# First expert layer transposed in three f16 terms, weights split by GpSimd

### Which function is being tuned?

```python
scores = jnp.einsum('bach,baCh->bacC', k, q)
masked = jnp.where(causal, scores, jnp.float32(-MASK_VAL))
attn = jax.nn.softmax(masked / np.float32(np.sqrt(D_HEAD)), axis=-1)
z = jnp.einsum('bacC,baCh->bach', attn, v)
out = jnp.einsum('aeh,bach->bce', W_O, z)
...
logits = xf @ gate_w + gate_b
top_l, top_i = jax.lax.top_k(logits, K)
gates = jax.nn.softmax(top_l, axis=-1)
...
buf = jnp.zeros((E, C, D), x.dtype).at[fe, pos].set(xf[tok], mode='drop')
h = jax.nn.gelu(jnp.einsum('ecd,edh->ech', buf, w1) + b1[:, None, :], approximate=False)
y = jnp.einsum('ech,ehd->ecd', h, w2) + b2[:, None, :]
rows = y[fe, jnp.minimum(pos, C - 1)] * (fg * valid.astype(x.dtype))[:, None]
out = jnp.zeros_like(xf).at[tok].add(rows)
...
x = x + s * g
```

### What does the change do?

The first layer is computed with its output transposed, so that the hidden layer lies on partitions as the second layer needs it, and `hidT` is gone. Its operands are now f16 halves: the weights are split into a high and a low half by GpSimd (a copy and a subtraction over 1024 columns a unit), the tokens by ScalarE and VectorE while they leave PSUM, and three products (high by high, high by low, low by high) are added up. The order of the hidden columns is permuted by the host so that the second layer's weights lie in whole rows; weights and biases come in one transfer each. The low half of the attention weights moves from VectorE to GpSimd for all pairs after the second. The first two tokens of a batch of units are transposed in one use (`toks`), and the small uses of the second, middle and last pairs stand at other steps.

```diff
@@ -55,6 +55,8 @@
 ROWS = S // P
 E, CAP, HID, K = 64, 64, 512, 3
 HB = HID // P
+W1_ROW = 2 * HID + 2 * HB
+W2_ROW = 2 * HID + D
 EPS = 1e-5
 MASKED = 1e10 / 8
 SCALE = -1.0 / 8
@@ -89,14 +91,13 @@
 
 
 MIDDLE = {
-    1: [("rsum", 1, 1)], 2: [("pv", 1, 1)], 4: [("out", 1, 1), ("hidT", 0)], 5: [("q", 1, 0), ("q", 1, 1)],
-    7: [("down", 0), ("hidT", 1)], 8: [("tok", 0)], 9: [("tok", 1), ("down", 1), ("hidT", 2)],
-    10: [("hidT", 3)], 11: [("k", 1, 0), ("k", 1, 1)], 12: [("down", 2), ("down", 3)],
-    13: [("hidT", 4), ("v", 1, 0)], 14: [("rsum", 0, 0), ("up", 0)], 15: [("pv", 0, 0)],
-    16: [("out", 0, 0), ("v", 1, 1)], 17: [("rsum", 0, 1)], 19: [("tok", 2), ("up", 1)], 20: [("down", 4)],
-    21: [("q", 0, 0), ("q", 0, 1)], 23: [("k", 0, 0), ("pv", 0, 1)], 25: [("tok", 3), ("up", 2), ("out", 0, 1)],
-    26: [("rsum", 1, 0), ("k", 0, 1)], 27: [("pv", 1, 0)], 28: [("up", 3)], 29: [("tok", 4), ("v", 0, 0)],
-    30: [("up", 4)], 31: [("out", 1, 0), ("v", 0, 1)],
+    1: [("rsum", 1, 1), ("toks", 0)], 3: [("pv", 1, 1)], 4: [("out", 1, 1)], 5: [("q", 1, 0), ("q", 1, 1)],
+    7: [("down", 0), ("v", 1, 0)], 9: [("down", 1)], 11: [("k", 1, 0), ("k", 1, 1)], 12: [("down", 2), ("down", 3)],
+    13: [("v", 1, 1)], 14: [("up", 0), ("rsum", 0, 0)], 15: [("tok", 2), ("pv", 0, 0)], 16: [("out", 0, 0)],
+    17: [("rsum", 0, 1)], 19: [("up", 1), ("tok", 3)], 21: [("down", 4), ("q", 0, 0), ("q", 0, 1)],
+    23: [("k", 0, 0), ("pv", 0, 1)], 24: [("up", 2)], 25: [("out", 0, 1), ("rsum", 1, 0)], 26: [("k", 0, 1)],
+    27: [("pv", 1, 0), ("tok", 4)], 28: [("up", 3)], 29: [("v", 0, 0)], 30: [("up", 4)],
+    31: [("out", 1, 0), ("v", 0, 1)],
 }
 
 FIRST = {
@@ -108,21 +109,21 @@
 }
 
 SECOND = {
-    1: [("rsum", 1, 1)], 2: [("pv", 1, 1)], 4: [("out", 1, 1)], 5: [("q", 1, 0), ("q", 1, 1)],
-    11: [("k", 1, 0), ("k", 1, 1)], 13: [("v", 1, 0)], 14: [("rsum", 0, 0)], 15: [("pv", 0, 0)],
-    16: [("out", 0, 0), ("v", 1, 1)], 17: [("rsum", 0, 1)], 18: [("tok", 0)], 19: [("tok", 1), ("up", 0)],
-    20: [("tok", 2), ("up", 1)], 21: [("q", 0, 0), ("q", 0, 1)], 22: [("up", 2)], 23: [("k", 0, 0), ("pv", 0, 1)],
-    25: [("tok", 3), ("out", 0, 1)], 26: [("rsum", 1, 0), ("k", 0, 1)], 27: [("pv", 1, 0)], 28: [("up", 3)],
-    29: [("tok", 4), ("v", 0, 0)], 30: [("up", 4)], 31: [("out", 1, 0), ("v", 0, 1)],
+    1: [("rsum", 1, 1)], 2: [("q", 1, 0)], 4: [("q", 1, 1), ("pv", 1, 1)], 8: [("out", 1, 1)], 10: [("k", 1, 0)],
+    11: [("k", 1, 1), ("v", 1, 0)], 12: [("rsum", 0, 0)], 15: [("pv", 0, 0)], 16: [("v", 1, 1)], 17: [("toks", 0)],
+    18: [("out", 0, 0), ("rsum", 0, 1)], 19: [("up", 0), ("tok", 2)], 20: [("up", 1)],
+    21: [("q", 0, 0), ("q", 0, 1)], 23: [("k", 0, 0), ("pv", 0, 1)], 25: [("up", 2)], 26: [("tok", 3), ("k", 0, 1)],
+    27: [("rsum", 1, 0), ("out", 0, 1)], 28: [("up", 3)], 29: [("tok", 4), ("v", 0, 0)],
+    30: [("up", 4), ("pv", 1, 0)], 31: [("v", 0, 1), ("out", 1, 0)],
 }
 
 FINAL = {
-    1: [("tok", 5), ("q", 1, 0), ("rsum", 1, 1)], 3: [("tok", 6), ("pv", 1, 1), ("hidT", 0)], 4: [("up", 5)],
-    5: [("hidT", 1)], 6: [("down", 0), ("q", 1, 1), ("k", 1, 0)], 7: [("down", 1), ("hidT", 2), ("hidT", 3)],
-    8: [("down", 2), ("hidT", 4)], 9: [("out", 1, 1), ("down", 3), ("up", 6)],
-    10: [("down", 4), ("hidT", 5), ("hidT", 6)], 11: [("down", 5), ("down", 6), ("k", 1, 1)], 12: [("v", 1, 0)],
-    14: [("rsum", 0, 0)], 15: [("pv", 0, 0)], 19: [("rsum", 0, 1)], 21: [("v", 1, 1)], 23: [("pv", 0, 1)],
-    25: [("out", 0, 0)], 27: [("rsum", 1, 0)], 30: [("pv", 1, 0)], 31: [("out", 1, 0), ("out", 0, 1)],
+    1: [("toks", 5), ("rsum", 1, 1)], 3: [("pv", 1, 1), ("down", 0)], 4: [("q", 1, 0), ("down", 1)],
+    6: [("up", 5), ("down", 2), ("q", 1, 1)], 7: [("down", 3)],
+    8: [("up", 6), ("down", 4), ("out", 1, 1), ("down", 5)], 9: [("down", 6)], 11: [("k", 1, 0)], 12: [("k", 1, 1)],
+    13: [("v", 1, 0), ("rsum", 0, 0)], 15: [("pv", 0, 0)], 16: [("v", 1, 1)], 19: [("rsum", 0, 1)],
+    22: [("out", 0, 0)], 23: [("pv", 0, 1)], 26: [("out", 0, 1)], 27: [("rsum", 1, 0)], 28: [("pv", 1, 0)],
+    31: [("out", 1, 0)],
 }
 
 
@@ -142,6 +143,7 @@
 CHUNK = chunk_plan()
 PLAN = {kind: misc_plan(kind) for kind in KINDS}
 CHUNKS = len(CHUNK)
+TOK_ORDER = {("toks", 0): 0, ("tok", 2): 1, ("tok", 3): 2, ("tok", 4): 3, ("toks", 5): 0}
 USES = {kind: len(PLAN[kind][1]) for kind in KINDS}
 FIRST_MID = 2
 MIDS = LAST - FIRST_MID
@@ -150,7 +152,7 @@
 BEFORE["last"] = BEFORE["mid"] + MIDS * USES["mid"]
 BEFORE["end"] = BEFORE["last"] + USES["last"]
 assert CHUNKS % 2 == USES["mid"] % 2 == 0
-GELUS = {"mid": {2: range(MID_FFN)}, "last": {2: range(MID_FFN), 9: (5, 6)}}
+GELUS = {"mid": {2: range(MID_FFN)}, "last": {2: range(MID_FFN), 7: (5, 6)}}
 
 ENDING = {("last", 22): [("sum", 0)], ("last", 29): [("sum", 1)],
           ("end", 1): [("sum", 2), ("finish", 0), ("finish", 1)], ("end", 2): [("finish", 2)],
...
@@ -220,13 +222,11 @@
         z_sb = sb("z_sb", [P, 2, W4])
 
         tok = sb("tok", [P, 3, D])
-        w1_sb = sb("w1_sb", [P, 3, 2, HID])
-        b1_sb = sb("b1_sb", [P, 3, HID])
-        w2_sb = sb("w2_sb", [P, MID_FFN, 2, HB, D])
-        b2_sb = sb("b2_sb", [P, MID_FFN, D])
-        tokT = sb("tokT", [P, 2, P])
+        w1_sb = sb("w1_sb", [P, 3, W1_ROW])
+        w1_hl = sb("w1_hl", [P, 2, 2, 2 * HID], F16)
+        w2_sb = sb("w2_sb", [P, MID_FFN, W2_ROW])
+        tokT_hl = sb("tokT_hl", [P, 2, 2, P], F16)
         hid = sb("hid", [P, MID_FFN, HID])
-        hidT = sb("hidT", [P, 2, HB, P])
         y_sb = sb("y_sb", [P, MID_FFN, D])
 
         gate_w_sb = sb("gate_w_sb", [P, E])
...
@@ -335,6 +338,21 @@
             bank, before, _ = misc(p, kind, use)
             eng.wait_ge(misc_done[bank], before + 1)
 
+        def tok_use(own):
+
+            first = own - own % MID_FFN
+            return ("toks", first) if own - first < 2 else ("tok", own)
+
+        def unit_slot(u):
+
+            return u % MID_FFN
+
+        def up_use(u):
+
+            p = min(1 + u // MID_FFN, LAST)
+            kind = "second" if p == 1 else "mid" if p < LAST else "last"
+            return p, kind, ("up", u % MID_FFN if kind != "last" else u - MID_FFN * (LAST - 2))
+
         def iterations(eng, body):
 
             body(0, "first")
@@ -354,8 +372,7 @@
                     sp.dma_start(x_sb[:, 4 * i:4 * i + 4, :], x_v[:, 4 * i:4 * i + 4, :]).then_inc(x_in[i], 16)
 
             def load_heads(pair):
-                for i, w in enumerate((wq, wk, wv)):
-                    sp.dma_start(w_qkv[:, i, :], w[pair, :, :]).then_inc(w_in, 16)
+                sp.dma_start(w_qkv[:, :, :].rearrange("p a b -> p (a b)"), wqkv[pair, :, :]).then_inc(w_in, 16)
 
             def load_wo(pair):
                 sp.dma_start(w_o[:, :], wo[pair, :, :]).then_inc(wo_in, 16)
@@ -370,26 +387,19 @@
                                      parts[DH * h:DH * h + DH, i, :]).then_inc(stacked[b], 16)
 
             def load_tok(pair, e):
-                sp.dma_start(tok[:, e % 3, :], slots[bass.ds(pair * P, P), :]).then_inc(ffn_in[e], 16)
+                sp.dma_start(tok[:, e % 3, :], slots[bass.ds(pair * P, P), :]).then_inc(tok_in[e], 16)
 
             def load_up(pair, e):
                 load_tok(pair, e)
                 load_first_layer(pair, e)
 
             def load_first_layer(pair, e):
-                sp.dma_start(w1_sb[:, e % 3, :, :],
-                             w1[bass.ds(pair * 2, 2), :, :].rearrange("e d h -> d e h")).then_inc(ffn_in[e], 16)
-                for i in range(2):
-                    sp.dma_start(b1_sb[64 * i:64 * i + 64, e % 3, :],
-                                 b1[bass.ds(pair * 2 + i, 1), :].to_broadcast([64, HID])).then_inc(ffn_in[e], 16)
+                sp.dma_start(w1_sb[:, e % 3, :], w1b[pair, :, :] if isinstance(pair, int) else
+                             w1b[bass.ds(pair, 1), :, :].rearrange("a p f -> (a p) f")).then_inc(w1_in[e], 16)
 
             def load_down(pair, e):
-                for i in range(2):
-                    sp.dma_start(w2_sb[:, e, i, :, :].rearrange("p a b -> p (a b)"),
-                                 w2[bass.ds(pair * 2 + i, 1), :, :].rearrange("e (p t) d -> (e p) (t d)", t=HB)
-                                 ).then_inc(down_in[e], 16)
-                    sp.dma_start(b2_sb[64 * i:64 * i + 64, e, :],
-                                 b2[bass.ds(pair * 2 + i, 1), :].to_broadcast([64, D])).then_inc(down_in[e], 16)
+                sp.dma_start(w2_sb[:, e, :], w2b[pair, :, :] if isinstance(pair, int) else
+                             w2b[bass.ds(pair, 1), :, :].rearrange("a p f -> (a p) f")).then_inc(down_in[e], 16)
 
             load_x(0)
             load_heads(0)
@@ -542,6 +552,22 @@
                     pool.indirect_dma_start(slots, bass.IndirectOffsetOnAxis(ap=to_slot[:, n:n + 1], axis=0),
                                             xn[:, t, :], None, bounds_check=E * CAP - 1,
                                             oob_is_err=False).then_inc(scattered, 16)
+
```

(125 more changed lines are left out.)

### What did one profiled run look like?

How to read it: one execution, slowest core, us unless ns; L and a number is a source line. 1 busy time by engine, 2 the same in 40 slices (tenths; PEclk the granted TensorE clock), 3 DMA queues, 4 the chain that set the end, 5 groups by cost and what they waited for, 6 DMA issues and landing times.

```text
span 684.1 us, 15188 instructions
## 1 busy us (share of the span) xinstructions
PE 630.0 (92%) x4888; PEld 407.2 (60%) x4888; DVE 442.8 (65%) x834; ACT 436.3 (64%) x1032; POOL 100.4 (15%) x113
## 2 busy tenths in 40 slices
PE   4588999799999999999999999999999999998970
PEld 1555565465666666775667656775667656675540
DVE  7689474665747575665846665675846657366773
ACT  3465655664686658775687648865587656876540
POOL 2001777300000000000000000000000000017773
PEclk9989999999999999999999999999999999999995
DMA  3605941231814576057723477056732466226122
GB/s 97 210 2 128 317 104 40 52 105 54 221 39 103 162 194 183 7 138 214 204 80 90 143 190 213 4 142 182 194 123 59 138 195 184 76 74 166 51 63 76
DMA packets 66068, 85.82 MB, mean 125 GB/s; under 512 B 10280, under 2 KB 31164, under 8 KB 66032
## 3 DMA queue, kind: packets, MB, share of 16 engines
q1 hardware_dynamic: 62960, 80.84, 42.4%
q0 software_dynamic: 3072, 4.52, 2.4%
HBM read 53.54 MB, written 8.39 MB: 91 GB/s over the span
## 4 chain that ended last, share of the span: by engine, by line
PE 73%; DVE 9%; POOL 6%; issue 5%; ACT 3%; DMA 1%; SPq 1%; POOLq 0%; DVEq 0%; ACTq 0%
PE ps_m L682 16%; PE ps_t L633 15%; PE ps_s L618 8%; PE ps_s L619 7%; PE ps_m L701 5%; PE ps_m L714 5%; PE ps_m L575 5%; POOL w_sb L551 4%; PE ps_m L690 3%; PE ps_m L707 3%; DVE row_min L1047 3%; PE ps_m L579 2%; POOL b_sb L551 2%; PE ps_m L661 2%; PE ps_s L621 2%
## 5 line engine op out<-in xcount | busy, mean ns | idle before, releaser
L787 ACT ACTIVATE probs<-ps_s,row_min 128x128 f32<-128x128 f32 (+7 forms) x256 | 190.2, 743 | 206.9 <-DVE row_min L1047 203.3
L1047 DVE TENSOR_REDUCE row_min<-ps_s 128x1 f32<-128x128 f32 (+7 forms) x256 | 191.0, 753 | 59.0 <-PE ps_s L621 55.6
L633 PE MATMUL ps_t<-ident,probs 128*128 128x128 f32 x1152 | 177.6, 277 | 10.6 <-DVE probsT L1062 5.9
L633 PEld LDWEIGHTS ps_t<-ident,probs 128*128 128x128 f32 x1152 | 123.7, 141 | 34.8 <-ACT probsT L806 10.2
L618 PE MATMUL ps_s<-q_hl,k_hh 128*128 128x512 f16 (+3 forms) x384 | 126.8, 330 | 13.6 <-ACT probs L787 9.7
L682 PE MATMUL ps_m<-probsT,v_sb 128*64 128x512 f32 (+3 forms) x768 | 130.9, 490 | 0.3 <-ACT probsT L806 0.3
L619 PE MATMUL ps_s<-q_hl,k_ll 128*128 128x512 f16 (+3 forms) x384 | 120.7, 328 | 0.0
L806 ACT ACTIVATE probsT<-ps_t 128x128 f32<-128x128 f32 (+3 forms) x256 | 111.1, 434 | 2.6 <-PE ps_t L633 1.8
L551 POOL DMA_INDIRECT w_sb<-results_dram,from_slot x36 | 36.5, 1014 | 495.0 <-DMA results_dram<-y_sb 484.4
L682 PEld LDWEIGHTS ps_m<-probsT,v_sb 128*64 128x64 f32 x768 | 52.7, 137 | 77.7 <-issue 68.7
L1062 DVE COPY probsT<-ps_t 128x512 f32<-128x512 f32 x128 | 87.3, 682 | 6.2 <-PE ps_t L633 6.2
(11 more groups left out here) (94 smaller groups left out, 585.9 us busy)
## 6 DMA issues: line engine op xcount, KB each, us to landing
w_sb<-w_in SPq DMA_DIRECT2D x32, 512.0 KB, 3.6
w_sb<-w_in SPq DMA_DIRECT2D x64, 256.0 KB
q_hl<-parts SPq DMA_DIRECT2D x64, 128.0 KB
k_hh<-parts SPq DMA_DIRECT2D x64, 128.0 KB
k_ll<-parts SPq DMA_DIRECT2D x64, 128.0 KB
b_sb<-b_in SPq DMA_DIRECT2D x64, 128.0 KB, 3.6
slots_dram<-w_sb SPq DMA_DIRECT2D x4, 512.0 KB, 4.1
b_sb<-b_in SPq DMA_DIRECT2D x64, 32.0 KB
```

What stands on the lines that cost most here:

```text
L633: last = pe.transpose(ps_t[n % 2][:, P * (j % GRP):P * (j % GRP) + P], probs[:, t % SLOTS, P * j:P * j + P], ident[:, :])
L787: act.activation(probs[:, t % SLOTS, 0:n], ps_s[t % 2][:, 0:n], ACT.Exp, bias=row_min[:, t % 4:t % 4 + 1], scale=-1.0, accum_out=row_sum[: ...
L1047: dve.tensor_reduce(row_min[:, t % 4:t % 4 + 1], ps_s[t % 2][:, 0:P * (i + 1)], AX_X, ALU.min).then_inc(min_ready, 1)
```

### How long did it take before?

| | |
|---|---|
| time, median of 3 runs (lowest to highest) | 684.57 us (684.01 to 684.78) |
| profiled execution: its time, its span | 685.96 us, 684.1 us |
| busy TensorE / VectorE / ScalarE / GpSimd | 630.0 / 442.8 / 436.3 / 100.4 us |
| share of the chain that ended last: TensorE, VectorE, GpSimd, ScalarE | 73%, 9%, 6%, 3% |
| mean granted TensorE clock | 0.982 |

### What did the forecast say?

TensorE was taken to set the time: 19 us of transposes plus 5 us from the first layer make 24 us off it, less 3 us of new waits, giving 663 us, range 654 to 673.

### Faster or slower?

Run time went down by 2.9%.

The kernel takes 665.65 us (median of 4 runs, 662.65 to 665.73) where it took 684.55 us beside it: a ratio of 0.9714, 95% interval 0.9687 to 0.9742, so 18.9 us less. The profiled execution of after is the quickest of its four (662.65 us, span 660.5 us); the other three lie within 0.13 us of each other at 665.7 us. The profiled execution of before (685.96 us, span 684.1 us) lies 1.4 us above its median.

The account below looks back on a forecast made before the run.

Parts of the forecast that it names:

- 24 us of TensorE's work: Whole run: 19 us from removed hidden-layer transposes plus 5 us from the first layer leave TensorE.
- new waits: TensorE: 3 us taken back, as token halves need ScalarE then VectorE before their bank is free.
- The transposes of the hidden layer: TensorE, 32 units: their removal saves 15 to 22 us, say 19, at 0.48 to 0.68 us a unit.
- The f16 first layer: TensorE: 24 matmuls of 35 ns, 0.84 us a unit against 1.01; 5 us gained, at worst 11 lost.
- the token halves: Tokens leaving PSUM: ScalarE then VectorE must read them before their bank is free; reason given for 3 us of waits.
- The new places of the small uses: Step tables of the pairs: the prediction has no term for moved uses; token transposes cost TensorE the same.
- The way to 690 us: Rival: 56 ns matmuls, and late splits or token halves stopping TensorE over 2 us in eight pairs; slower had 0.04.
- GpSimd's split: First-layer weights on GpSimd: two passes take 2 to 5 us a unit, hidden within 21 us of run per unit.
- The end: Final gathers hang on the last second layer, which comes earlier by all of the saving.

### Why the prediction came true, and what in it did not

The forecast was 663 us (654 to 673), from 24 us of TensorE's work that goes and 3 us of new waits; 665.65 us were measured. The main cause is the one that it named: TensorE sets the time of the pairs, and it has less to do. In the five middle pairs its busy time fell from 391.5 to 374.1 us and their length from 391.5 to 379.5 us; before, the trace shows no idle time of it there that another engine could have given back. With four transposes a unit put back on TensorE alone, without their copy, the kernel took 680.68 us, which by the ratios to the kernel before is 14.5 us over after, so that 14.5 us of the 18.9 us hang on that work. The 24 us came out as a sum: 17.5 us went from the 25 units of the middle pairs, 0.70 us a unit, where the forecast had 0.75 us. But that the time came out so near is in part luck: the waits were misplaced, and the step that decides whether the change gains at all was not in the forecast.

- **The transposes of the hidden layer were put at 19 us of the run.** Put back, their instructions had 19.9 us of busy time by themselves, but TensorE's work in the middle pairs rose by 12.8 us for 25 units, 0.51 us each or 16 us for all 32, and the run by 14.5 us. So 19 us was a little high.
- **The f16 first layer was put at 35 ns a matmul, 0.84 us a unit, a gain of 5 us.** That sets a mean busy time of the new shape against 1.01 us that the old layer took in the chain of waits. Like against like, the instructions' busy time fell from 34.5 to 27.7 us (36 ns a matmul, as priced), a gain of 6.8 us; in the chain a unit takes 0.70 us, 29 ns a matmul, where it took 1.01 us, and 32 x 0.31 = 10 us. So the gain was put too low, by 2 to 5 us. The Trainium skill's page "TensorE: Matmul & The Clock Gate" (Back-to-back issue gap) states a floor of about 25 ns for matmuls of up to 64 columns; the 29 ns measured here, with a weight load for each, lie just above it.
- **New waits were put at 3 us.** In the middle pairs TensorE's idle time rose from 0.0 to 5.5 us, and the trace names 4.0 us of it: 3.0 us for the copies of the transposed probabilities and 1.0 us for a readout of projections by VectorE. None of these waits is for the token halves that the forecast named as the reason. Over the whole span the idle time did not grow (54.1 and 54.0 us), as the second pair and the end stand still for less time than before; the forecast did not foresee this, and it made up for the waits.
- **The new places of the small uses were counted at nothing; this step failed.** The small uses are what TensorE does beside scores and transposed probabilities, each at a step that a table fixes. With the old tables and the new arithmetic the kernel took 703.13 us, 18 us slower than before the change: TensorE then stands still for 28.3 us of the middle pairs. Token halves are read from their bank by ScalarE and then by VectorE, where one VectorE copy did it before; with the token transposes in front of the attention output, as they stood, TensorE waits 2.3 us at that point in every middle pair. With only that place undone (the fourth unit's token transposes and the third unit's first layer in front of the attention output) the kernel took 679.66 us, and with VectorE making both halves there 667.28 us. So what costs there is ScalarE's turn behind its exponentials. The way to 690 us that the prediction named, token halves that stop TensorE for over 2 us in each pair, is what the old places do.
- **The second pair has no transposes of the hidden layer, and only 2.0 us of TensorE's busy time went, but it became 4.7 us shorter.** With its old table alone it took 81.4 us in place of 74.2 us, with the same TensorE work. So the new arithmetic gains there only with the new places; what these would give the old arithmetic was not run. The trace of before also has a fall of the granted clock in this pair (0.59 in the mean from 134 to 138 us, 1.00 for the whole pair after); its part of the 4.7 us was not separated.
- **GpSimd's split was expected to hide, at 2 to 5 us a unit.** It took 3.2 us, and no wait of TensorE on it shows. The Trainium skill's page "GPSIMD Engine Reference" (Elementwise — side-by-side cycle accounting) gives 4497 ns for a sum of two operands of 2048 f32 elements, by which 1024 would take an estimated 2.25 us; the trace has 2.14 us for the subtraction of 1024. The Trainium skill's page "Perfetto Trace Analysis" (Optimizing Scalar/DVE Operations) says that GpSimd and VectorE share a read port of SBUF, so that work moved between them might not help; here VectorE's row minima took 753 ns before and 752 ns after, but they read PSUM, so no run here tests that port.
- **The end was to come earlier by all that the last second layer does.** That layer was read out 26.5 us earlier (582.7 and 609.2 us), the end came 23.6 us earlier in the profiled executions. The gathers no longer stand on the chain; attention's last output product does, at 651.8 us. With the last pair's old table the gathers are on it again and the kernel took 668.84 us.

What stays open: of what the old places cost the middle pairs, 14.7 of 28.8 us were not assigned to single places. One part of it is the granted clock, which fell to 0.50 for 3.4 us in four of the five middle pairs, right after such a standstill. The merged transfers and the move of the attention weights' low half from VectorE to GpSimd were not undone by themselves; in the middle pairs, where TensorE had no idle time, the trace leaves them nothing to gain, but what they did to the second pair and the end is not known.

### What carries over to other kernels?

When a tile leaves PSUM through two engines in place of one, count how long its bank is held, through the queues of both, and place no product that needs the bank before both have read it; here one place at the wrong step cost 2.8 us a middle pair, of the 3.5 us of work that the change saved in it. If TensorE has no idle time in a stretch, most of what is taken from it is paid out (here 12.0 of 17.5 us), until the engines that empty its banks fall behind. A chain that runs beside the one that ends last, here attention beside the gathers, caps what an earlier start of the latter can give.

### What was not expected of the hardware?

An f16 first layer of 24 products with 64 columns, each with its own 128 x 128 weight load, took TensorE less time in the chain (0.70 us) than 2 f32 products of 512 columns that use 64 columns of the array each (1.01 us), although it adds up three terms. And a standstill cost more than its length: with all the old places the granted clock was 0.50 for 3.40 us after TensorE had been busy for 2.50 of 4.80 us, and eight output products took 2.08 us then (1.16 us at full clock with the one old place). The standstill alone does not decide it: the same wait of 2.3 us stood in all five middle pairs of both programs, and the clock fell in four of them with all the old places and in one with the one old place.
